# FFN down products: high part of h first, low part one position later

### What is the reference?

```python
def _L0_ffn_ref(x, gate_w, gate_z, gate_s, up_w, up_z, up_s, down_w, down_z, down_s):
    # weights are integer codes; (code - zero) * scale, scales and zeros per 128 rows
    gate = jax.nn.silu(jnp.dot(x, gate_proj))
    up = jnp.dot(x, up_proj)
    return jnp.dot(gate * up, down_proj)

x = x + _L0_attn_a_ref(_layernorm(x), ...)   # gated MLP that keeps the larger half of each row
x = x + _L0_ffn_ref(_layernorm(x), ...)      # FFN 0
x = x + _L0_attn_b_ref(_layernorm(x), ...)   # attention, 32 heads
x = x + _L0_ffn_ref(_layernorm(x), ...)      # FFN 1
```

### What does the change do?

The first down product of a block waits for hf_hi in place of hf_lo. At each position j the two products with the high part of h for tile j are issued. The products with the low part follow one position later: none at j = 0, tile 0 at j = 1, tile 1 at j = 2, tiles 2 and 3 at j = 3; the wait for hf_lo stands ahead of the products of j = 1. A position has 2, 3, 3 and 4 matmuls where it had 3, 3, 3 and 3.

```diff
                         elif ib == 0 and c == 1:
                             pe.wait_ge(df_added, CH)
-                        pe.wait_ge(hf_lo, m0 + ib + 1)
+                        pe.wait_ge(hf_hi, m0 + ib + 1)
                         if f == 0:
                             pe.wait_ge(q_lo, (H // CW) * (ib + 1))
-                    mm3(ps[:, j, :], [q[:, j * P:(j + 1) * P] for q in h_t[ib % 2]], [q[:, ib, :] for q in fd],
-                        ib == 0, False)
+                    elif j == 1:
+                        pe.wait_ge(hf_lo, m0 + ib + 1)
+                    for part in range(2):
+                        pe.matmul(ps[:, j, :], h_t[ib % 2][0][:, j * P:(j + 1) * P], fd[part][:, ib, :],
+                                  start=ib == 0 and part == 0, stop=False)
+                    for i in ((), (0,), (1,), (2, 3))[j]:
+                        pe.matmul(ps[:, i, :], h_t[ib % 2][1][:, i * P:(i + 1) * P], fd[0][:, ib, :],
+                                  start=False, stop=False)
```

### What did one profiled run look like?

How to read it: one execution, slowest core, us unless ns; L and a number is a source line. 1 busy time by engine, 2 the same in 40 slices (tenths; PEclk the granted TensorE clock), 3 DMA queues, 4 the chain that set the end, 5 groups by cost and what they waited for, 6 DMA issues and landing times.

```text
span 846.6 us, 11812 instructions
## 1 busy us (share of the span) xinstructions
PE 797.0 (94%) x4073; PEld 330.1 (39%) x4073; DVE 691.9 (82%) x1201; ACT 429.9 (51%) x588; POOL 440.7 (52%) x648
## 2 busy tenths in 40 slices
PE   8999999988899969999999999998999899999997
PEld 4545554543334524444533211111123344444443
DVE  7786746759999768898857799998998789878875
ACT  6786556465334224443302488885873544444442
POOL 0387877965676207766664948944802221223211
PEclk9999999999999989999999999998999999999999
DMA  9755543331222050000170103214533000000001
GB/s 366 228 150 153 159 144 107 107 105 38 57 58 55 1 223 1 1 1 1 38 112 2 36 17 64 61 30 52 47 27 29 0 1 1 1 26 26 1 1 50
DMA packets 49337, 54.54 MB, mean 64 GB/s; under 512 B 11660, under 2 KB 40316, under 8 KB 49276
## 3 DMA queue, kind: packets, MB, share of 16 engines
q1 hardware_dynamic: 41980, 47.86, 20.7%
q0 software_dynamic: 7296, 5.91, 4.2%
HBM read 41.02 MB, written 2.10 MB: 51 GB/s over the span
## 4 chain that ended last, share of the span: by engine, by line
PE 59%; DVE 24%; ACT 6%; issue 4%; POOL 4%; DMA 2%; SPq 0%; DVEq 0%; ACTq 0%
PE ps L1590 16%; DVE work L1340 13%; PE ps L1439 12%; PE ps L1441 11%; PE ps L1440 11%; ACT work L667 3%; PE ps L1752 3%; DMA x<-in_x 2%; PE ps L1725 2%; DVE wa L1180 2%; DVE wa L1191 2%; POOL work L542 1%; POOL wa L563 1%; PE ps L1537 1%; DVE work L948 1%
## 5 line engine op out<-in xcount | busy, mean ns | idle before, releaser
L1590 PE MATMUL ps<-work,wf 128*128 128x512 f16 x896 | 233.2, 384 | 11.2 <-ACT wa L756 3.8
L542 POOL TENSOR_TENSOR work<-work 128x512 f16<-128x512 f32 x56 | 64.9, 1159 | 218.0 <-ACT work L765 218.0
L1340 DVE TENSOR_REDUCE work<-ps 128x1 f16<-128x512 f32 x256 | 159.4, 682 | 11.0 <-PE ps L1725 10.7
L818 ACT ACTIVATE wa<-ps 128x1024 f32<-128x1024 f32 x128 | 126.6, 1025 | 50.9 <-PE ps L1738 50.9
L1180 DVE SCALAR_TENSOR_TENSOR wa<-ps,work,wa 128x512 f32<-128x512 f32 x168 | 125.1, 745 | 23.0 <-PE ps L1590 15.8
L1191 DVE SCALAR_TENSOR_TENSOR wa<-ps,work,wa 128x512 f32<-128x512 f32 x168 | 125.3, 746 | 14.2 <-PE ps L1590 7.7
L1590 PEld LDWEIGHTS ps<-work,wf 128*128 128x128 f16 x896 | 85.6, 99 | 126.4 <-ACT wa L756 8.6
L756 ACT ACTIVATE wa<-ps,work 128x512 f32<-128x512 f32 x112 | 76.1, 679 | 99.5 <-PE ps L1590 99.5
L1439 PE MATMUL ps<-wa,work 128*128 128x512 f16 (+1 forms) x328 | 120.8, 368 | 3.7 <-DVE work L1051 2.0
L1441 PE MATMUL ps<-wa,work 128*128 128x512 f16 (+1 forms) x328 | 120.8, 368 | 0.0
L1440 PE MATMUL ps<-wa,work 128*128 128x512 f16 (+1 forms) x328 | 120.7, 368 | 0.0
(11 more groups left out here) (153 smaller groups left out, 1193.5 us busy)
## 6 DMA issues: line engine op xcount, KB each, us to landing
work<-in_gate_z SPq DMA_DIRECT2D x28, 128.0 KB, 2.9
work<-in_gate_w SPq DMA_DIRECT2D x28, 128.0 KB, 3.1
work<-in_up_z SPq DMA_DIRECT2D x28, 128.0 KB, 2.9
work<-in_up_w SPq DMA_DIRECT2D x28, 128.0 KB, 3.0
work<-in_down_z SPq DMA_DIRECT2D x28, 128.0 KB, 3.0
work<-in_down_w SPq DMA_DIRECT2D x28, 128.0 KB, 2.2
work<-in_down_s SPq DMA_DIRECT2D x28, 128.0 KB, 2.9
work<-in_qkvw SPq DMA_DIRECT2D x1, 3072.0 KB, 10.1
```

What stands on the lines that cost most here:

```text
L542: pool.tensor_tensor(h_t[b][1], h_f[b], h_t[b][0], ALU.subtract).then_inc(hf_lo, 1)
L818: act.activation(probs[kb % PB][:, t % 2, :, :], ps[:, 3 + t % 2 * 2:5 + t % 2 * 2, :], ACT.Exp, scale=HD ** -0.5).then_inc(exp_done, 1)
L1340: dve.tensor_reduce(maxima[:, p % 2, at:at + 1], ps[:, r % 3, :], AX, ALU.max).then_inc(max_done, 1)
L1590: mm = pe.matmul(ps[:, bank, :], w[:, g, ib * P:(ib + 1) * P], x_in[part][:, g, :], start=part == 0, stop=part == 1)
```

### How long did it take before?

| | |
|---|---|
| time, median of 3 runs | 846.89 us (845.48 to 847.25) |
| profiled execution, its time | 848.42 us |
| profiled execution, its span | 846.6 us |
| TensorE busy | 797.0 us, 94% of the span |
| VectorE busy | 691.9 us, 82% |
| ScalarE busy | 429.9 us, 51% |
| GpSimd busy | 440.7 us, 52% |
| chain that ended last | PE 59%, DVE 24%, ACT 6%, issue 4%, POOL 4% |

### What did the forecast say?

TensorE was taken to bound the FFN where the change acts. Gains of 0.8 (FFN 0, first chunk), 1.3 (second chunk) and 1.4 us (FFN 1) sum to 3.5, so 846.9 - 3.5 = 843.4 us, range 841.9 to 845.9.

### Faster or slower?

About level: a run takes 0.3% less time than it did.

The kernel with the change takes 844.71 us (median of 11 runs, 842.02 to 846.46), the kernel before 846.89 us (median of 11, 845.29 to 848.79). The ratio is 0.997, interval 0.9957 to 0.9984: by the ratio 2.5 us are won, 1.4 to 3.6 by the interval; the two medians lie 2.2 us apart.

The account below looks back on a forecast made before the run.

Parts of the forecast that it names:

- That all waits on the low part would vanish: In FFN blocks: waits of at most 0.7 us should all vanish, the low part being asked for 1.3 us later.
- First chunk of FFN 0, 0.8 us of 3.2: Of 3.2 us in 9 waits, 0.8 us won; most of it would return as a wait for evictions, VectorE being busy.
- Second chunk of FFN 0, 1.3 us: 0.67 us at its first block plus 0.7 us of late low parts while GpSimd prepares attention weights: 1.3 us won.
- FFN 1, 1.4 us: 0.72 us at the first block of one chunk and 0.7 us for the other: 1.4 us won.
- That the wait inside the block might empty TensorE's pipeline, 8.8 us: 0.17 us lost in each of 52 blocks, 8.8 us, giving 852.2 us; held unlikely, chance of slower 0.04.

### Why was the prediction right, and where it missed?

The change makes each block of down products begin with the high part of h, which is there one GpSimd operation earlier, and takes the low part one position later. The forecast was 843.4 us (841.9 to 845.9), 3.5 us under the kernel before. Measured were 844.71 us against 846.89, ratio 0.997 (0.9957 to 0.9984), a gain of 2.5 us by the ratio: within the range, with the mechanism as foretold and one term of the sum much too large. The main cause is that TensorE, which works in program order, no longer stands at the head of a block waiting for GpSimd's low part: these waits fell from 5.3 us in 14 to 0.4 us in one. With the new order kept and only that wait put back, the waits came back (3.9 us in 12) and the time was that of before within its interval, 0.9993 (0.998 to 1.0007).

- *That all waits on the low part would vanish.* All but one did. The one left, 0.45 us in FFN 0's second chunk, comes at the end of the blocks in which GpSimd also prepares attention weights. There the 1.3 us of slack were too few: the forecast took GpSimd's lateness from the kernel before, but TensorE now came earlier, and GpSimd began that low part 31.81 us after the matmul ahead of the chunk's first down product, where before it was 31.44. With the low products two positions later the wait was gone and that chunk was 0.68 us shorter.
- *First chunk of FFN 0, 0.8 us of 3.2.* This step failed in its size. Measured from fixed matmul to fixed matmul the chunk and the stage behind it took 108.20 us before and 108.03 with the change, and 107.94 to 108.25 in four variants of the change, one of which leaves FFN 0 untouched (108.25). So the gain is between nothing and 0.2 us. VectorE is nearly full there, 52.97 of 55 us before. TensorE's waits on GpSimd fell by 3.2 us, those for VectorE to free a bank rose from 1.2 to 4.0 us, and one for ScalarE to free a bank from 0.38 to 1.38. TensorE came to these groups earlier and left them at the same time, 3.95 us after the same matmul in both kernels at the wait for ScalarE, 31.67 and 31.69 us after it at one for VectorE. The forecast had named VectorE and not ScalarE, and still kept a part of the last wait; but at the end of the chunk TensorE ran into a new wait of 0.46 us, for the high part of h that ScalarE writes after VectorE's product.
- *Second chunk of FFN 0, 1.3 us.* 1.10 us by the trace, and so near the forecast partly by luck: errors offset. Each wait cost some 0.16 us more than its idle time, while one wait of 0.45 us stayed and a group right behind the first block gave 0.15 us back.
- *FFN 1, 1.4 us.* 0.69 and 0.87 us, 1.56 in all. The forecast had only the two waits at the heads of the chunks, 0.72 and 0.7 us. With the change made in FFN 1 alone its chunks were shorter by 0.69 and 0.93 us, and the ratio of the times was 0.9978 (0.9967 to 0.9989). In the last chunk 0.2 us of it come from the order: the last groups stand one matmul nearer, and the wait for the last high part fell from 0.46 to 0.24 us, with the order alone as well.
- *That the wait inside the block might empty TensorE's pipeline, 8.8 us.* It did not. Where the low part is there in time, the matmuls around that wait follow each other at the usual 0.22 us: four of them up to the first one behind it took 0.88 us.
- *The sum.* 0.8 + 1.3 + 1.4 = 3.5 us was forecast; the trace gives 0.17 + 1.10 + 1.56 = 2.8 us and the times 2.5. The term for FFN 0's first chunk is 0.63 us of the difference; the errors of the other two, 0.2 us too much and 0.16 too little, nearly offset.

The spans of the two profiled executions differ by 3.4 us, which looks like the forecast and is not it. In attention, whose code is the same, the two traces differ by 1.42 us; there TensorE ran for a shorter while at 1.2 GHz (granted clock 0.86 and not 0.72 over the same 12 us). The kernel with the change in FFN 1 alone, which runs behind attention, had the short stretch as well, and the one with the low part still later had the long one, so it does not go with the change. The Trainium skill, page "TensorE: Matmul & The Clock Gate", section "What's actually happening", calls the number of slow matmuls at a kernel's start "run-variable". Here it is a stretch in the middle of the kernel that varies, and with it attention: 262.80 and 262.82 us in the two traces with a granted clock of 0.86, 263.68 to 264.27 us in the four with 0.72 or 0.73. What picks the length of that stretch stays open.

### What carries over to other kernels?

Where an engine works in program order, let the products whose operand comes first open the block, and move those with the late operand behind independent work; one position was enough for nearly all waits, and two won little more, since groups then reached their banks too early. Before counting such waits as gain, look at each stretch for the engines that set the pace beside the waiting one: in the chunk that VectorE and ScalarE paced, the waits on GpSimd only turned into waits on them. And measure a stretch from one fixed instruction to another, in both traces, so that a change of the clock elsewhere is not taken for a gain.

### What did the runs show of the hardware?

- A wait on TensorE costs more than the idle time that the profile shows. In the head of FFN 1's first block the idle time was 0.72 us, yet the starts moved together by 0.87 us. A 512-column matmul's record lasts 0.38 us while the next one may start 0.22 us after it, so some 0.16 us of every wait lie under the record. The Trainium skill, page "Perfetto Trace Analysis", section "Tensor Engine Instruction (MATMUL, LD_WEIGHTS)", says that the profiler computes the end of a matmul, as an estimate. The spacing of the starts is thus the better measure.
- TensorE's clock fell to 1.2 GHz in two places in every kernel, behind a wait of about 4.2 us ahead of FFN 0's second chunk and in attention around two waits of 1.02 and 1.24 us (1.08 in one kernel). In some traces it was low in other places too: between 64 and 70 us and between 186 and 192 us before and after the change, near 187 us with the order alone, in neither with the other three kernels. None of these lies in the four stretches of the FFNs. In attention the granted clock of the 12 us differed from trace to trace between 0.72 and 0.86, and attention's length with it by 1.4 us, more than half of what the change is worth.
- GpSimd's operations on equal tiles did not all take the same time: while it prepared attention weights, a subtraction of 128 by 512 elements took 1.16 us as a rule, 1.48 us once in the kernel before, and 1.48 and 1.70 us in the kernel after, the 1.70 ahead of the one wait on the low part that is left. That it caused this wait was not tried; with the low part two positions later one took 1.69 us and no wait followed.
